# Layer-norm weight read from a PSUM bank, turned ffn tiles through other banks, and new instruction orders in a gated attention and ffn block

**Profile.** One profiled execution on the slowest core, in us unless ns is written; L12 is line 12 of the kernel. 1 busy time (PEld: TensorE's weight loads), 2 busy tenths in 40 slices (PEclk: granted clock), 3 DMA queues, 4 the chain that ended last, 5 costly groups with the idle time before them and its releaser, 6 DMA issues.

```text
span 121.7 us, 1899 instructions
## 1 busy us (share of the span) xinstructions
PE 117.5 (97%) x568; PEld 95.4 (78%) x568; DVE 94.9 (78%) x190; ACT 85.8 (71%) x183; POOL 96.5 (79%) x111
## 2 busy tenths in 40 slices
PE   7999999999999999999999999999999999999980
PEld 6478888888887988878889888878888888888870
DVE  0178989987996995699957992998859948988991
ACT  3454899999999979267998794469997972245200
POOL 2249999929079989999985999994748999999970
PEclk9999999999999999999999999999999999999999
DMA  3999699743562320027761302557000013220045
GB/s 104 338 337 342 195 404 370 257 143 107 137 187 108 96 76 5 3 104 270 270 218 32 140 5 86 169 176 240 18 0 5 5 57 115 86 86 0 0 153 192
DMA packets 10109, 17.15 MB, mean 141 GB/s; under 512 B 1522, under 2 KB 2036, under 8 KB 10100
## 3 DMA queue, kind: packets, MB, share of 16 engines
q1 hardware_dynamic: 9808, 16.78, 40.4%
q10 hardware_dynamic: 292, 0.26, 0.7%
HBM read 12.59 MB, written 4.19 MB: 138 GB/s over the span
## 4 chain that ended last, share of the span: by engine, by line
PE 96%; DVE 2%; issue 0%
PE ps_y L446 37%; PE ps_ffn L459 23%; PE ps_score L381 7%; PE ps_turn L413 6%; PE ps_score L413 3%; PE ps_score L536 3%; PE ps_y L413 3%; PE ps_ffn L348 2%; PE ps_turn L333 2%; PE ps_y L404 2%; PE ps_ffn L404 2%; PE ps_score L390 1%; PE ps_turn L381 1%; PE ps_y L528 1%; PE ps_ffn L475 1%; PE ps_ffn L357 1%
## 5 line engine op out<-in xcount | busy, mean ns | idle before, releaser
L951 POOL TENSOR_TENSOR xt_lo<-xt_raw,xt_hi 128x512 fp32r<-128x512 f32 x16 | 22.0, 1380 | 5.6 <-ACT xt_hi L587 3.2
L446 PE MATMUL ps_y<-pt_hi,xt_hi 128*128 128x512 f32 x64 | 18.0, 402 | 0.0
L446 PE MATMUL ps_y<-pt_hi,xt_lo 128*128 128x512 f32 x64 | 17.5, 395 | 0.0
L446 PE MATMUL ps_y<-pt_lo,xt_hi 128*128 128x512 f32 x64 | 17.5, 395 | 0.0
L459 PE MATMUL ps_ffn<-w_sign,zt_hi 128*128 128x512 f32 x60 | 17.2, 408 | 0.0
L459 PE MATMUL ps_ffn<-w_sign,zt_lo 128*128 128x512 f32 x60 | 16.5, 396 | 0.0
L575 ACT ACTIVATE prob<-ps_score,neg_max 128x512 f32<-128x512 f32 x14 | 9.5, 681 | 9.9 <-DVE neg_max L723 9.9
L446 PEld LDWEIGHTS ps_y<-pt_hi,xt_lo 128*128 128x128 f32 x64 | 12.0, 188 | 2.9
L446 PEld LDWEIGHTS ps_y<-pt_lo,xt_hi 128*128 128x128 f32 x64 | 12.0, 188 | 2.9
L790 DVE SCALAR_TENSOR_TENSOR ffn<-ps_ffn,rstd,gain 128x512 f32<-128x512 f32 x14 | 10.4, 745 | 4.6 <-PE ps_ffn L459 3.1
L446 PEld LDWEIGHTS ps_y<-pt_hi,xt_hi 128*128 128x128 f32 x64 | 11.7, 188 | 2.4
(11 more groups left out here) (192 smaller groups left out, 273.3 us busy)
## 6 DMA issues: line engine op xcount, KB each, us to landing
xt_raw<-in_x_t_dram SPq DMA_DIRECT2D x16, 256.0 KB, 2.9
ctx_sb<-in_ctx_t_dram SPq DMA_DIRECT2D x8, 256.0 KB, 5.1
x_sb<-in_x_dram SPq DMA_DIRECT2D x8, 256.0 KB, 4.6
ctx_sb<-in_x_dram SPq DMA_DIRECT2D x8, 256.0 KB, 5.7
out_dram<-x SPq DMA_DIRECT2D x8, 256.0 KB, 2.0
out_dram<-ctx_sb SPq DMA_DIRECT2D x7, 256.0 KB, 2.0
w_raw<-in_weight_t_dram SPq DMA_DIRECT2D x4, 256.0 KB, 6.9
ln_w<-in_ln_weight_dram SPq DMA_DIRECT2D x1, 256.0 KB, 5.8
```

Source lines behind the costliest of these rows:

```text
L446: mm = pe.matmul(ps_y[t % 2][:, :], lhs[:, t, k, :], rhs[:, k, :], start=(k == 0 and i == 0), stop=(k == KN - 1 and i == 2))
L951: nc.gpsimd.tensor_tensor(xt_lo[:, t, :, :], xt_raw[:, t, :, :], xt_hi[:, t, :, :].bitcast(f32), ALU.subtract).then_inc(xt_lo_done, 1)
```

**Timings so far.**

- time, median of 3: 123.71 us (123.65 to 123.78)
- the profiled execution's own span: 121.7 us
- TensorE busy (PE): 117.5 us, 97%
- VectorE busy (DVE): 94.9 us, 78%
- ScalarE busy (ACT): 85.8 us, 71%
- GpSimd busy (POOL): 96.5 us, 79%
- chain that ended last: PE 96%, DVE 2%
- TensorE, 61 to 74 us: 13.00 of 13.00 us busy, granted clock 1.00
- last matmul starts: 117.96 us

**Computes.**

```python
q = einsum(ctx, Wq) + bq;  k = einsum(ctx, Wk) + bk            # 128 wide
attention = softmax(einsum('bnd,bmd->bnm', q, k))
x = x + tanh(g_xattn) * einsum('bln,bmn->blm', layernorm(x), attention)
xn = (x - mean) * rsqrt(var + EPS) * ln_weight + ln_bias
x = x + tanh(g_ffn) * (xn @ sign(weight).T * max(abs(weight)) * gamma + beta)
```

**Change tried.**

`ln_w` still arrives in SBUF; ScalarE copies it once into the bank `ps_turn[1]`, and centring reads it there. The turned ffn tiles, which used both `ps_turn` banks in turn, go to `ps_turn[0]` and to score banks, with waits for those banks. The weight loads are issued ahead of the first x_t loads. Every engine's `back` is reordered.

```diff
+        def turn_bank(b, t):
+            if b == B - 1:
+                return (ps_turn[0], ps_turn[0], ps_score[0], ps_score[1])[t]
+            return (ps_turn[0], ps_score[1], ps_turn[0], ps_turn[0])[t]
...
# SyncE
+            for k in range(KN):
+                sp.dma_start(w_raw[:, k, :], weight_t[k * P:(k + 1) * P, :]).then_inc(w_in[k], 16)
             for t in range(T):
                 load_xt(0, t)
-            for k in range(KN):
-                sp.dma_start(w_raw[:, k, :], weight_t[k * P:(k + 1) * P, :]).then_inc(w_in[k], 16)
...
# TensorE, scores
+                if 0 < b  and t == T - 1:
+                    pe.wait_ge(zt_lo_done, T * (b - 1) + 2)
...
# TensorE, turn_ffn
-                turn(ps_turn[t % 2], zw[:, t, :], zt_ready)
+                if turn_bank(b, t) is ps_turn[0]:
+                    if T * b + t > 0:
+                        pe.wait_ge(zt_lo_done, T * b + (t if b >= B - 1 or t != 2 else 1))
+                else:
+                    pe.wait_ge(exp_done, min(T * (b + 1) + 2, T * B))
+                turn(turn_bank(b, t), zw[:, t, :], zt_ready)
...
# TensorE, back
                 attend(b, 1)
                 if is_first(b):
                     sum_bias()
+                turn_ffn(b, 0)
                 scores(b + 1, 1)
-                turn_ffn(b, 0)
                 attend(b, 2)
-                turn_ffn(b, 1)
                 if is_first(b):
                     spread_max()
                 scores(b + 1, 2)
+                turn_ffn(b, 1)
+                feed(b, 0)
                 scores(b + 1, 3)
-                feed(b, 0)
                 attend(b, 3)
...
# ScalarE, back
+                stats_x(b + 1, 0)
                 exps(b + 1, 0)
-                stats_x(b + 1, 0)
...
                 exps(b + 1, 1)
-                normalise(b + 1, 0)
                 turned_ffn_hi(b, 0)
                 square_x1(b, 0)
+                normalise(b + 1, 0)
+                turned_ffn_hi(b, 1)
                 normalise(b + 1, 1)
-                turned_ffn_hi(b, 1)
+                stats_x(b + 1, 1)
                 square_x1(b, 1)
-                stats_x(b + 1, 1)
+                split_xt(b + 1, 0)
                 exps(b + 1, 2)
                 exps(b + 1, 3)
...
# ScalarE, once, after the signs of the weights
+            act.wait_ge(ln_w_in, 16)
+            act.wait_ge(proj_lo, 8)
+            nc.scalar.activation(ps_turn[1][:, :], ln_w[:, :], ACT.Copy).then_inc(ln_w_moved, 1)
...
# VectorE, centre
-                                               in1=ln_w[:, :], op0=ALU.add, op1=ALU.mult)\
+                                               in1=ps_turn[1][:, :], op0=ALU.add, op1=ALU.mult)\
...
# VectorE, before the first batch's centre
-            dve.wait_ge(rows_in, 48)
+            dve.wait_ge(ln_w_moved, 1)
```

More of the change, by code:

```diff
@@ L134, in flamingo_block_kernel @@
         rows_in = sem("rows_in")
+        ln_w_in = sem("ln_w_in")
+        ln_w_moved = sem("ln_w_moved")
         swap_in = sem("swap_in")
@@ L264, in _ @@
             sp.dma_start(lnb_col[:, :], ln_bias_t[:, :]).then_inc(gates_in, 16)
+            for k in range(KN):
+                sp.dma_start(w_raw[:, k, :], weight_t[k * P:(k + 1) * P, :]).then_inc(w_in[k], 16)
             for t in range(T):
                 load_xt(0, t)
-            for k in range(KN):
-                sp.dma_start(w_raw[:, k, :], weight_t[k * P:(k + 1) * P, :]).then_inc(w_in[k], 16)
-            for row, dst in ((ln_weight, ln_w), (gamma, gain), (beta, shift)):
+            for row, dst, arrived in ((ln_weight, ln_w, ln_w_in), (gamma, gain, rows_in), (beta, shift, rows_in)):
                 sp.dma_start(dst[:, :], row.rearrange("(a n) -> a n", a=1).broadcast_to([P, N]))\
-                  .then_inc(rows_in, 16)
+                  .then_inc(arrived, 16)
             sp.wait_ge(proj_ready, 3)
@@ L307, in _ @@
             sp.wait_ge(out_done, T * (B - 1) + 2)
+            t = T - 1
             sp.dma_start(out[B - 1, 2 * P:3 * P, :], x1_buf[(B - 1) % 2][:, 2, :])\
               .then_inc(out_stored[(B - 1) % 2][2], 16)
-            t = T - 1
             sp.wait_ge(last_out_done, 2)
@@ L623, in turned_ffn_hi @@
                 nc.scalar.activation(zt_hi[:, t % 2, :, :],
-                                     ps_turn[t % 2][:, :].rearrange("p (k m) -> p k m", k=KN), ACT.Copy)\
+                                     turn_bank(b, t)[:, :].rearrange("p (k m) -> p k m", k=KN), ACT.Copy)\
                          .then_inc(zt_hi_done, 1)
             def back(b):
+                stats_x(b + 1, 0)
                 exps(b + 1, 0)
-                stats_x(b + 1, 0)
                 if is_first(b):
@@ L643, in back @@
                 normalise(b + 1, 2)
-                normalise(b + 1, 3)
-                split_xt(b + 1, 0)
                 turned_ffn_hi(b, 2)
@@ L648, in back @@
                 turned_prob_hi(b + 1, 1)
+                normalise(b + 1, 3)
+                split_xt(b + 1, 1)
                 turned_prob_hi(b + 1, 2)
                 square_x1(b, 2)
+                square_x1(b, 3)
                 turned_prob_hi(b + 1, 3)
-                square_x1(b, 3)
-                split_xt(b + 1, 1)
                 split_xt(b + 1, 2)
+                split_xt(b + 1, 3)
                 turned_ffn_hi(b, 3)
                 bias_x(b + 1, (0, 1))
-                split_xt(b + 1, 3)
                 bias_x(b + 1, (2, 3))
@@ L776, in turned_ffn_lo @@
                 nc.vector.tensor_tensor(zt_lo[:, t % 2, :, :],
-                                        ps_turn[t % 2][:, :].rearrange("p (k m) -> p k m", k=KN),
+                                        turn_bank(b, t)[:, :].rearrange("p (k m) -> p k m", k=KN),
                                         zt_hi[:, t % 2, :, :].bitcast(f32), ALU.subtract).then_inc(zt_lo_done, 1)
@@ L803, in back @@
                 add_y(b, 1)
+                row_max(b + 1, 1)
                 invert(b + 1, 0)
-                row_max(b + 1, 1)
                 mean_x1(b, 1)
-                centre(b, 1)
-                invert(b + 1, 1)
                 if is_first(b):
@@ L812, in back @@
                     nc.vector.tensor_reduce(w_max[:, :], w_maxes[:, :], AX.X, ALU.max).then_inc(wmax_done, 1)
+                centre(b, 1)
+                stats_x(b + 1, (2,))
                 turned_ffn_lo(b, 0)
-                stats_x(b + 1, (2,))
+                invert(b + 1, 1)
                 add_y(b, 2)
+                turned_ffn_lo(b, 1)
                 row_max(b + 1, 2)
-                turned_ffn_lo(b, 1)
                 if is_first(b):
@@ L821, in back @@
                     dve.wait_ge(scale_done, 1)
+                    dve.wait_ge(rows_in, 32)
                     dve.wait_ge(tanh_done, 2)
@@ L826, in back @@
                 mean_x1(b, 2)
+                centre(b, 2)
                 invert(b + 1, 2)
-                centre(b, 2)
                 invert(b + 1, 3)
+                stats_x(b + 1, (3,))
                 add_y(b, 3)
                 mean_x1(b, 3)
-                stats_x(b + 1, (3,))
                 turned_ffn_lo(b, 2)
                 scale_ffn(b, 0)
+                centre(b, 3)
                 turned_prob_lo(b + 1, 0)
-                centre(b, 3)
                 turned_prob_lo(b + 1, 1)
@@ L839, in back @@
                 turned_prob_lo(b + 1, 3)
+                turned_ffn_lo(b, 3)
                 scale_ffn(b, 1)
-                turned_ffn_lo(b, 3)
                 scale_ffn(b, 2)
@@ L863, in last @@
                 mean_x1(b, 0)
+                add_y(b, 1)
                 centre(b, 0)
-                add_y(b, 1)
                 mean_x1(b, 1)
+                add_y(b, 2)
                 centre(b, 1)
-                add_y(b, 2)
                 turned_ffn_lo(b, 0)
@@ L875, in last @@
                 centre(b, 3)
+                turned_ffn_lo(b, 2)
                 scale_ffn(b, 0)
-                turned_ffn_lo(b, 2)
                 dve.wait_ge(ffn_ready, 1 + T * b + 2)
@@ L1010, in back @@
             def back(b):
+                split_xt(b + 1, 0)
                 add_shift(b, 0)
-                add_shift(b, 1)
                 if b > 0:
                     power2(b, 0)
-                split_xt(b + 1, 0)
                 scale_x(b + 1)
+                add_shift(b, 1)
+                split_xt(b + 1, 1)
+                power2(b, 1)
                 add_shift(b, 2)
-                power2(b, 1)
-                split_xt(b + 1, 1)
+                split_xt(b + 1, 2)
                 add_ffn(b, 0)
+                split_xt(b + 1, 3)
+                add_ffn(b, 1)
+                add_ffn(b, 2)
                 add_shift(b, 3)
[L1022 to L1025, removed]
                 add_ffn(b, 3)
@@ L1068, in _ @@
                 split_xt(0, t)
-            pool.wait_ge(rows_in, 48)
+            pool.wait_ge(rows_in, 32)
             nc.gpsimd.tensor_scalar(shift[:, :], shift[:, :], tanh_g[:, 1:2], 1.0, ALU.mult, ALU.mult)\
```

**Estimate beforehand.** TensorE was taken to bound the kernel from first matmul to last; 123.71 us plus 0.1 for spread_max and a few hundredths for a first-batch wait gave 123.85 us, no change, range 123.5 to 124.6.

**Effect.** The edit cost 0.62% of the run time.

Over 20 runs the changed kernel takes 123.94 us (median; 123.52 to 124.78). The kernel before, in 20 runs that include its first three, takes 123.24 us (122.64 to 123.93), so those first three, at 123.71, were among its longer ones. The ratio is 1.0062, with a 95% interval of 1.0042 to 1.0082: the change makes the kernel slower by 0.6%, some 0.7 us.

What follows compares the result with a forecast made beforehand.

Steps and rivals of the forecast that it cites:

- TensorE bounds the kernel, so VectorE's gain is worth nothing: Whole span: matmuls abut until about 118.2 us, so the 7.7 us saved in VectorE's centring shortens nothing that sets the end.
- The price of the new bank: Fourth score tile waits for VectorE's read: 1.96 us needed against TensorE's 2.31, leaving 0.35 us in each of three batches.
- The way to a slower end that was named: ScalarE's evacuation 0.6 us late; the fourth score tile waits some 0.3 us in each of three batches, giving 124.7 us.
- spread_max (the transpose of the weight's maximum), now alone and not behind other transposes, costs about 0.1 us: On TensorE, spread_max no longer stands behind other transposes: about 0.1 us more.
- In the first batch the copy of ln_w delays centring by about a microsecond, inside slack: ScalarE's added copy of some 0.6 us starts VectorE's first-batch centring about a microsecond later, inside slack.
- a few hundredths of waiting: Term of the sum for a wait in the first batch: a few hundredths of a microsecond.

**Why the time fell inside the range, though the sum lacked a term.**

The main cause, shown: the change issues the four weight loads ahead of the first x_t loads. In the profiled execution GpSimd then waits 0.90 us for the first x_t tile, ahead of the small operations that yield the bias of x; ScalarE starts late on its list of bias, signs and the new copy of ln_w, and VectorE on its first centring. TensorE loses 0.85 us in batch 0 (15.85 instead of 15.00 us from the first attention matmul to the fourth attention tile). In all five profiled executions with the weights ahead of all x_t loads GpSimd waits for that tile (0.41 to 1.36 us); in the three with at least the first x_t load ahead it doesn't. The kernel became slower by a ratio of 1.0062 (1.0042 to 1.0082), from 123.24 to 123.94 us. With all x_t loads ahead again the ratio to the kernel before is 1.0014 (0.9984 to 1.0044), with only the first of them 1.0014 (0.9984 to 1.0045). The new load order in the old kernel alone gives 1.0037 (1.0014 to 1.0060).

Point by point:

- *TensorE bounds the kernel, so VectorE's gain is worth nothing.* Right. Centring fell from 1408 and 1049 ns to 745 in all tiles, VectorE's busy time by 7.4 us where 7.7 was estimated, and from the fourth attention tile of batch 0 to the end both traces take 85.1 us.
- *The price of the new bank is a wait of the fourth score tile, until VectorE has read the second turned tile from it; 0.35 us of margin in each batch.* Right for batches 1 and 2, where the starts of TensorE's matmuls follow each other without a gap. The changed kernel in batch 1 (TensorE, then VectorE's read):

```profile
58.54 0.60 PE L422 MATMUL ps_score<-ident,zw 128*128 128x128 f32 x4
58.89 1.18 PE L473 MATMUL ps_ffn<-w_sign,zt_hi 128*128 128x512 f32 x4
59.91 1.10 PE L473 MATMUL ps_ffn<-w_sign,zt_lo 128*128 128x512 f32 x4
60.85 0.40 PE L390 MATMUL ps_score<-k_hi,q_hi 128*128 128x512 f32 x1
```

```profile
59.81 0.69 DVE L793 TENSOR_TENSOR zt_lo<-ps_score,zt_hi 128x512 fp32r<-128x512 f32 x1 [0.79 <-ACT zt_hi L637]
```

  The score tile at 60.85 follows the second half of the feed after 0.94 us, and VectorE's read ended at 60.50, 0.35 us ahead of it. The way to a slower end that was named (ScalarE late, 0.3 us in each of three batches) is so not what happened: the wait exists in the first batch alone, 0.28 us, and comes from VectorE's late start there. Where the addition ahead of VectorE's read was moved behind it, the wait vanished from the trace but the median did not fall (ratio 1.0068, 1.0042 to 1.0093), so it isn't shown that this wait carries the loss.
- *spread_max (the transpose of the weight's maximum), now alone and not behind other transposes, costs about 0.1 us.* Near: from the end of the third attention tile to the fourth TensorE takes 3.80 us before and 3.88 after, the wait of 0.28 taken out.
- *In the first batch the copy of ln_w delays centring by about a microsecond, inside slack; a few hundredths of waiting.* This is the step that failed. The first centring began 6.90 us after the first attention matmul (27.63 - 20.73), before 4.61 (26.22 - 21.61): 2.29 us later, not one. With the x_t loads ahead again, and the copy still there, it began 5.77 us after it, 1.16 us later than before, and TensorE lost nothing in batch 0 (15.00 us): for the copy alone the step was right. The sum lacked the load order altogether; it was in the diff, and it took the slack on which the copy counted. The x_t loads were issued 2.35 us later, and GpSimd, which before the change found its first tile already landed, now stood idle for 0.90 us until it came. The waits came to 0.12 us ahead of the bias sum, 0.34 ahead of the first turn and 0.28 ahead of the fourth score tile, instead of a few hundredths.
- *123.85 us, 123.5 to 124.6, no change.* The time, 123.94, lies so near by luck: the base, 123.71, was 0.47 us above the 123.24 of 20 runs, and the sum added 0.14 us where 0.70 came, 0.56 too little; the two errors all but cancel. A loss of 0.6% is small enough for "same" (0.47) if a change under 2% counts as none; as a change clear of its interval it is on the side of "slower" (0.36).

What stays open: how the loss divides between the load order and the rest (the copy, the new orders). Two single executions give a hint. With the new load order alone in the kernel before, GpSimd's first cast of x_t began 2.05 us ahead of the first attention matmul, much as in the changed kernel (2.11), and TensorE lost 0.23 us up to the fourth attention tile of batch 0 and 0.4 us behind it, most of it in batch 1, waiting for the rest of an x_t tile from a late GpSimd. The changed kernel lost 0.85 us up to that tile and nothing behind it. With the first centring reading ln_w from SBUF (the other fifteen still the bank) the ratio is 1.0024 (0.9999 to 1.0049) over eight of twelve runs and 1.0071 by the means of all, so what the copy carries behind a late list isn't settled. Putting the first turn behind a score tile, which covers the wait of 0.34 us, gave 1.0078 (1.0048 to 1.0108): that wait alone is no cause.

**What to carry to other kernels.**

In a kernel whose bounding engine never rests, a gain on another engine is worth nothing, while a delay of a first input costs what goes beyond the slack behind it; so read the order of the first loads in a diff before the inner loop. Two changes that draw on the same slack (a later load, an added copy) must be priced together: here the copy alone fitted into it in the execution traced. A wait list that names no wait is no proof for a pipelined engine: compare the pitch of equal groups, and compare traces from a common event, since the start of a single execution may differ by more than the effect.

**What the runs showed of the hardware.**

VectorE's centring with both tensors in SBUF took between 732 and 1900 ns before the change; with one of them in PSUM all sixteen take 735 to 749. In the kernel before, the ten that took over 0.85 us all overlap a GpSimd instruction on a whole tile, as here (VectorE, then GpSimd):

```profile
52.79 1.49 DVE L764 SCALAR_TENSOR_TENSOR zw<-ctx_sb,neg_mean,ln_w 128x512 f32<-128x512 f32 x1
```

```profile
52.44 1.29 POOL L968 TENSOR_TENSOR x<-x,ffn 128x512 f32<-128x512 f32 x1
53.69 1.75 POOL L951 TENSOR_TENSOR xt_lo<-xt_raw,xt_hi 128x512 fp32r<-128x512 f32 x1
```

The centring overlaps GpSimd's addition for 0.94 us (52.79 to 53.73) and takes 1.49 us, twice its 0.745; GpSimd's next operation, which takes 1.29 us on the first x_t tile (at 18.80 us), takes 1.75. In the changed kernel the centring at 56.09 us lies wholly inside two additions of GpSimd (54.72 to 57.27) and takes 0.75 us. The Trainium skill, "SBUF — State Buffer", section "Who interferes with whom", says that a VectorE instruction with two SBUF inputs contends with a GpSimd instruction that reads SBUF, and that one with at most one SBUF input, outside the modes in which it uses two ports, does not. The trace agrees, with 1.49 us for two SBUF inputs beside GpSimd and 0.75 for one.
